# Routing weights computed on VectorE instead of GpSimd, an earlier first block, and the last product of half the slots summed in 128 columns

### Which function is being tuned?

```python
xn = layernorm(x)
# recurrence, per sequence
p = cumprod(a); p_prefix = clip(shift(p), 1e-7)
h = p_prefix * cumsum(normed_x / p_prefix)
# experts
logits = xn @ gate_w + gate_b
topv, topi = top_k(logits, 2); probs = softmax(topv)
for e in range(8):
    we = sum(probs * (topi == e))
    z = (xn @ w1[e] + b1[e]) * (xn @ w2[e] + b2[e])
    s = silu(z @ wg[e] + bg[e])
    out += we * (s @ w3[e] + b3[e])
result = x + h + out
```

### Which lines change?

The routing weights of all blocks are computed on VectorE, in the three instructions that blocks 0 to 6 had; GpSimd's `weigh` and the semaphore `s_lead` go. In the last product, the first 128 slots of a block get three products of 128 columns each into one sum, where a product of 256 columns made two sums that VectorE added; the second 128 slots stay as they were. ScalarE's and VectorE's preparations for the recurrence are put in another order, so that step 0 stands ahead of the square roots and of the last part of the block table, rows of the first blocks are loaded earlier, and 20 products of TensorE that nothing reads (`WARM`) go.

```diff
@@ sync: bring_rows and the start
-                    if not at.static or at.plus(k - 4) >= FIRST:
-                        sp.wait_ge(s_lead, at.plus(k - 3))
...
+            for j in range(2):
+                bring_rows(At(0, j), 0)
             sp.wait_ge(s_wl, E)
             sp.wait_ge(s_ball, 1)
             bring_first(At(0, 0), 0)
-            for j in range(2):
-                bring_rows(At(0, j), 0)
+            bring(At(0, 0))
@@ gpsimd
-            def weigh(k):
...
             for j in range(NBLK):
                 at = At(j // BODY, j % BODY)
-                if FIRST <= j + 4 < NBLK:
-                    weigh(j + 4)
                 pool.wait_ge(s_y, j + 1)
@@ scalar
+            def squares(b):
+
+                part = slice(place(b * TIME), place(b * TIME) + TIME)
+                eng.wait_ge(s_wl, E - 1 if b == 0 else E)
+                eng.wait_ge(s_dec, b + 1)
+                a.activation(mult[:, b * TIME:(b + 1) * TIME], decay[:, part], ACT.Square).then_inc(s_a2, 1)
...
                 if at.has(0):
-                    if at.static and at.plus(0) < FIRST:
-                        eng.wait_ge(s_xl, at.plus(1))
-                    else:
-                        eng.wait_ge(s_lead, at.plus(1))
+                    eng.wait_ge(s_xl, at.plus(1))
                     a.activation(wtanh[:, at.slot(0, RING), :], pairs[:, at.slot(0, RING), :, 0], ACT.Tanh, scale=0.5).then_inc(s_wtanh, 1)
...
             step(At(-1, BODY - 1))
+            squares(1)
+            powers(3)
+            squares(2)
+            squares(3)
+            step(At(0, 0))
             for b in range(BATCH):
@@ vector: step
-                    if at.static and at.plus(1) < FIRST:
-                        if at.has(-3):
-                            eng.wait_ge(s_y, at.plus(-2))
+                    if at.has(-3):
+                        eng.wait_ge(s_y, at.plus(-2))
+                    if at.has(1):
                         routed = xg[:, s, :, P:ROW]
-                        v.scalar_tensor_tensor(chosen[:], routed[:, :, 3:4].broadcast_to((P, HALVES, 2)), of[:, at.plus(1):at.plus(1) + 1],
+                        v.scalar_tensor_tensor(chosen[:], routed[:, :, 3:4].broadcast_to((P, HALVES, 2)), of[:, at.plus(1):at.plus(1) + 1] if at.static else of[:, bass.ds(at.plus(1), 1)],
                                                routed[:, :, 0:2], ALU.is_equal, ALU.mult).then_inc(s_chosen, 1)
...
                     eng.wait_ge(s_yhi, at.plus(-1))
-                    for h in range(HALVES):
+                    for h in range(1, HALVES):
                         to = y[:, at.slot(-2, RING), h, :]
@@ vector: after the first stage
             step(At(-1, BODY - 1))
-            for q in range(4):
-                clips(0, q)
+            enqueue(len(UPDATES) - 1)
+            below(0)
+            below(1)
+            table(len(UPDATES) - 1)
+            below(2)
+            below(3)
             for j in range(FIRST):
                 step(At(j // BODY, j % BODY))
+                if j == 0:
+                    for q in range(4):
+                        clips(0, q)
@@ tensor
-            spread(len(UPDATES) - 1)
...
-            for n in range(WARM):
-                t.matmul(p_s2[:], ident[:].bitcast(BF16)[:, 0:P], sel[:, 0:4 * P], start=True, stop=True)
...
-                            t.matmul(both.rearrange("p (q c) -> p q c", q=2), sh[:, k, slots], w3t[:, 2 * k:2 * k + 2, bass.ds(e, P)],
-                                     start=k == 0, stop=False)
+                            if h == 0:
+                                t.matmul(high, sh[:, k, slots], w3t[:, 2 * k, bass.ds(e, P)], start=k == 0, stop=False)
+                                t.matmul(high, sh[:, k, slots], w3t[:, 2 * k + 1, bass.ds(e, P)], start=False, stop=False)
+                            else:
+                                t.matmul(both.rearrange("p (q c) -> p q c", q=2), sh[:, k, slots], w3t[:, 2 * k:2 * k + 2, bass.ds(e, P)],
+                                         start=k == 0, stop=False)
...
+            step(At(-1, BODY - 1))
+            step(At(0, 0))
+            spread(len(UPDATES) - 1)
```

More of the change, by code:

```diff
@@ L64 @@
 PADT = TIME + 1
-WARM = 20
 LN_EPS, CLIP = 1e-5, 1e-7
@@ L450, in _ @@
             sp.reg_load(experts[1:], eoff[0:1, 0:BODY])
-            steps(sp, bring, range(0, FIRST), range(LOOPED, NBLK))
+            steps(sp, bring, range(1, FIRST), range(LOOPED, NBLK))
             for i in range(RING):
@@ L660, in _ @@
                     gates(q)
+                if g == 4:
+                    powers(0)
                 if g + 2 < CHUNKS:
@@ L663, in _ @@
                     to_xnT(g + 2)
[L664 to L671, removed]
+                if g == 5:
+                    powers(1)
+                if g == 6:
+                    squares(0)
+            powers(2)
             def step(at):
                 if at.has(0):
-                    if at.static and at.plus(0) < FIRST:
-                        eng.wait_ge(s_xl, at.plus(1))
-                    else:
-                        eng.wait_ge(s_lead, at.plus(1))
+                    eng.wait_ge(s_xl, at.plus(1))
                     a.activation(wtanh[:, at.slot(0, RING), :], pairs[:, at.slot(0, RING), :, 0], ACT.Tanh, scale=0.5).then_inc(s_wtanh, 1)
@@ L727, in _ @@
             a.activation(spt[:, 0:1], one[:], ACT.Silu)
-            steps(eng, step, range(0, FIRST), range(LOOPED, NBLK + 2))
+            steps(eng, step, range(1, FIRST), range(LOOPED, NBLK + 2))
             orr = out.rearrange("b (c p) h -> p (b c) h", p=P)
@@ L947, in _ @@
                     softplus()
-                if g + 1 in UPDATES:
+                if g + 1 in UPDATES[:-1]:
                     enqueue(UPDATES.index(g + 1))
@@ L953, in _, with below @@
                     gated((3, 4, 6).index(g))
-            table(len(UPDATES) - 1)
-            for b in range(BATCH):
+            def below(b):
                 part = slice(b * TIME, (b + 1) * TIME)
@@ L1162, in _ @@
                     pe.wait_ge(s_ball, 1)
+                if g in (4, 5):
+                    turn(g + 2)
                 for q in PRODUCTS[g]:
                     gates(q)
-                if g + 2 < CHUNKS:
+                if g < 4:
                     turn(g + 2)
-            spread(len(UPDATES) - 1)
+            pe.wait_ge(s_logits, CHUNKS)
             pe.wait_ge(s_const, 1)
-            pe.wait_ge(s_gate, 2 * GQ)
-            for n in range(WARM):
-                t.matmul(p_s2[:], ident[:].bitcast(BF16)[:, 0:P], sel[:, 0:4 * P], start=True, stop=True)
-            pe.wait_ge(s_table, 4 * len(UPDATES))
             pe.wait_ge(s_bparts, 32)
@@ L1246, in _ @@
             pe.sem_inc(s_Th, 2)
+            step(At(-1, BODY - 1))
+            step(At(0, 0))
+            spread(len(UPDATES) - 1)
+            pe.wait_ge(s_gate, 2 * GQ)
+            pe.wait_ge(s_table, 4 * len(UPDATES))
             load(0)
             cols = loaded(FIRST - 2)
-            for j in range(-1, FIRST):
+            for j in range(1, FIRST):
                 step(At(j // BODY, j % BODY), cols[j - 2] if j >= 2 else None, load_next=FIRST - 2 if j == FIRST - 1 else None)
```

### What did one profiled run look like?

How to read it: one execution, slowest core, us unless ns; L and a number is a source line. 1 busy time by engine, 2 the same in 40 slices (tenths; PEclk the granted TensorE clock), 3 DMA queues, 4 the chain that set the end, 5 groups by cost and what they waited for, 6 DMA issues and landing times.

```text
span 315.7 us, 6730 instructions
## 1 busy us (share of the span) xinstructions
PE 231.2 (73%) x1632; PEld 200.9 (64%) x1633; DVE 235.7 (75%) x796; ACT 202.5 (64%) x513; POOL 220.0 (70%) x316
## 2 busy tenths in 40 slices
PE   0574683861829899998989989898889898997400
PEld 0452443440318898987888979787789787886400
DVE  4499988987556986888888778787778676775481
ACT  4727575588594678867777568667566677685300
POOL 8427877877777847777677767776767677767750
PEclk9999587867887999999999979999999999998755
DMA  5934744125875886987768687887966968859996
GB/s 140 274 119 135 209 139 135 34 93 161 249 262 176 297 287 251 348 292 267 269 222 321 206 258 267 225 311 275 246 235 248 272 238 266 272 199 221 304 267 155
DMA packets 63353, 72.16 MB, mean 229 GB/s; under 512 B 12330, under 2 KB 51277, under 8 KB 63328
## 3 DMA queue, kind: packets, MB, share of 16 engines
q1 hardware_dynamic: 49616, 59.13, 56.7%
q0 software_dynamic: 8768, 10.63, 13.2%
q10 hardware_dynamic: 4944, 2.12, 2.5%
HBM read 18.96 MB, written 12.75 MB: 100 GB/s over the span
## 4 chain that ended last, share of the span: by engine, by line
POOL 38%; issue 23%; DMA 3%; POOLq 1%; PE 1%; DVE 1%; ACT 1%
POOL expert_rows L571 17%; POOL pairs L556 4%; POOL flag L552 4%; POOL slot_rows L536 4%; POOL both L554 3%; POOL idx L560 3%; POOL mult L580 3%; DMA mult<-L_attn_x 3%; POOLq L571 1%; DVE mult L1006 0%; POOLq L147 0%; PE bank L1236 0%; PE bank L1191 0%; PE bank L1193 0%; ACT rows L685 0%
## 5 line engine op out<-in xcount | busy, mean ns | idle before, releaser
L571 POOL DMA_INDIRECT expert_rows<-rows,idx x78 | 82.1, 1052 | 46.9 <-POOL idx L560 23.6
L536 POOL DMA_INDIRECT slot_rows<-rows,posu x64 | 71.8, 1121 | 25.2 <-issue 18.9
L1016 DVE SCALAR_TENSOR_TENSOR rows<-bank,bst,rows 128x256 f32<-128x256 f32 x78 | 34.1, 478 | 32.2 <-ACT rows L685 32.1
L1191 PE MATMUL bank<-xh,w 128*128 128x256 f32 x156 | 48.1, 308 | 11.3 <-DVE xl L1033 10.1
L1191 PE MATMUL bank<-zh,wgs 128*128 128x256 f32 x156 | 48.0, 308 | 1.2 <-DVE zl L1036 1.2
L1236 PE MATMUL bank<-w3t,sh 128*128 x156 | 42.4, 338 | 6.2 <-issue 4.0
L1192 PE MATMUL bank<-zh,wgs 128*128 128x256 f32 x156 | 44.6, 286 | 0.0
L1193 PE MATMUL bank<-xl,w 128*128 128x256 f32 x156 | 44.6, 286 | 0.0
L1193 PE MATMUL bank<-zl,wgs 128*128 128x256 f32 x156 | 44.5, 286 | 0.0
L1192 PE MATMUL bank<-xh,w 128*128 128x256 f32 x156 | 44.5, 285 | 0.0
L1191 PEld LDWEIGHTS bank<-xh,w 128*128 128x128 f32 x156 | 30.2, 194 | 16.9 <-DVE rows L1016 7.4
(11 more groups left out here) (179 smaller groups left out, 619.0 us busy)
## 6 DMA issues: line engine op xcount, KB each, us to landing
w<-wt SPq DMA_DIRECT2D x39, 512.0 KB
wgs<-wt SPq DMA_DIRECT2D x39, 512.0 KB, 3.4
rows<-slot_rows SPq DMA_DIRECT2D x39, 132.0 KB, 2.8
mult<-L_ffn_w SPq DMA_DIRECT2D x24, 128.0 KB, 3.1
rows<-L_attn_x SPq DMA_DIRECT2D x8, 256.0 KB, 5.8
mult<-L_ffn_wg SPq DMA_DIRECT2D x8, 256.0 KB, 3.5
mult<-L_attn_x POOLq DMA_DIRECT2D x8, 256.0 KB, 6.0
gx<-expert_rows SPq DMA_DIRECT2D x8, 256.0 KB, 5.1
```

Source lines behind the costliest of these rows:

```text
L536: g.indirect_dma_start(out=slots_dram, in_=rows[:, c, :], in_offset=None, out_offset=bass.IndirectOffsetOnAxis(ap=posu[:, c, k:k + 1], axi ...
L571: g.indirect_dma_start(out=ys_dram, in_=y[:, at.slot(0, RING), h, :], in_offset=None, out_offset=bass.IndirectOffsetOnAxis(ap=idx[:, at.sl ...
L1016: last = v.scalar_tensor_tensor(z[:, f, :], p_x2[:, f * BLK:(f + 1) * BLK], bst[:, at.slot(0, RING), KF + f:KF + f + 1], x1s[:, f, :], ALU ...
L1191: t.matmul(dst, w_hi, hi, start=start, stop=False)
```

### How long did it take before?

| | |
|---|---|
| median of 3 runs | 317.79 us (317.65 to 318.87) |
| the profiled execution | 317.58 us, its span 315.7 us |
| TensorE busy | 231.2 us, 73% |
| VectorE busy | 235.7 us, 75% |
| ScalarE busy | 202.5 us, 64% |
| GpSimd busy | 220.0 us, 70% |
| chain that ended last | GpSimd 38%, issue 23% of the span |

### Faster or slower?

Faster: a run takes 5.8% less time than it did.

The changed kernel takes 300.12 us (median of 4 runs, 299.87 to 301.12); beside it the kernel before takes 318.33 us (317.65 to 321.33). The ratio is 0.942, 95% interval 0.935 to 0.948. The execution shown here took 301.12 us, the longest of the four; its span is 299.1 us, where that of the kernel before was 315.7 us.

A forecast was written before the change was run, and what follows sets the result against it. GpSimd was taken to pace the kernel before, TensorE and VectorE the changed one. Block 9 at 131 us plus 29 blocks of 4.75 us gives 269; with an unchanged tail 300 us, 8 times in 10 between 293 and 308.

The forecast's parts named there:

- What paced the kernel before: From the ninth block on, GpSimd's two scatters and four small weighing instructions pace the kernel before, 5.19 us a block.
- ScalarE's wait for the weighing: In the kernel before, ScalarE waits 1.51 us for GpSimd's weighing before its first work on a block.
- The pace after: With the weighing off GpSimd, TensorE and VectorE pace the blocks: about 4.75 us each.
- one term that does not show: Two more TensorE products a block add 0.24 us to about 4.5 us.
- nearly even: Per block VectorE gains three weighing instructions, 0.40 us, and loses one add of about 0.3 us.
- stretch a step to 5.5 us: Counter-case: VectorE's added instructions before the next block's first products lengthen each block, ending at about 321 us; no separate chance.
- The start: Block 9's first ScalarE work comes at 131 us instead of 136.3; the earlier first block buys little by itself.
- The step that failed: Four result buffers hold the early blocks until scatters leave after GpSimd's dispatch; first buffer free near 120.5 us.
- The sum: Block 9's start plus 29 blocks: 131 + 29 x 4.75 = 269 us instead of 286.9, 18 us less in all.
- The tail: The stretch after block 38's first ScalarE work stays as long as before.

### Why was the prediction right, and where two of its terms were off?

**What paced the kernel before: right, and the cause of the gain.** The prediction said that GpSimd, with two scatters and four small dependent instructions a block, paced the blocks. Moving the weighing (each slot's weight and target row) to VectorE in the otherwise unchanged kernel took 317.08 us to 300.82 us; putting it back on GpSimd in the changed kernel gave 317.43 us. That is the main cause: 16.3 of some 18 us. The mechanism is GpSimd's time. When GpSimd executed four such instructions on data that nothing reads and no engine waited for them, the kernel took 312.01 us: GpSimd came late with the scatters, and the four result buffers filled up. With the real weighing put back the median was 5.4 us longer still. In the traces of these two GpSimd has a cycle of 5.10 and 5.27 us a block with no long wait for another engine in either, and over 20 blocks that gives the 3.4 us by which the profiled executions differ. So ScalarE's wait for the weighing, which the prediction named, shows that GpSimd is late; nothing in these traces shows it to cost more than that.

**The pace after: 0.08 us too long, with one term that does not show.** The prediction took 4.5 us a block from a stretch in which GpSimd did not hold the kernel back, added 0.24 us for two more products, and called VectorE nearly even: 4.75 us. Measured from block 9 to block 38: 4.67 us. The term that does not show is the 0.24 us: with the wide product put back for the first half of the slots, so two products fewer and one add of VectorE more a block, the pace was also 4.67 us. About 0.17 us a block come on top of the 4.5 us with or without these products; whether VectorE's added work makes them was not isolated. The three weighing instructions cost VectorE about what was read for blocks 0 to 6, 0.40 us; the timeline of the changed kernel has them from 203.95 to 204.33, 0.38 us.

```profile
203.95 0.20 DVE L1014 SCALAR_TENSOR_TENSOR chosen<-rows,of 128x4 f32<-128x4 f32 x1
...
204.18 0.16 DVE L1017 SCALAR_TENSOR_TENSOR pairs<-chosen,rows 128x2 f32<-128x2 f32 x1
...
204.26 0.15 DVE L1018 SCALAR_TENSOR_TENSOR idx<-chosen,rows 128x2 uint32<-128x2 f32 x1
...
204.33 0.42 DVE L1019 TENSOR_TENSOR xl<-bank,xh 128x256 fp32r<-128x256 f32 x1
```

They lie between a block's multiplication and the operand of the next block's first products, where the prediction feared that they could stretch a step to 5.5 us. They did not: even with both adds left on VectorE the step was 4.67 us.

**The start: wrong by 4 us.** The prediction put block 9's first ScalarE work at 131 us instead of 136.3, since the first result buffer would come free near 120.5 us. It came at 134.90; in the kernel before the trace has it at 135.46. The step that failed is the estimate that only the four buffers hold the early blocks back. No wait of ScalarE for a buffer shows between 92 and 135 us. The early blocks are held earlier, by memory: the result buffer shares the memory of the token rows, and the kernel lets ScalarE write block 0's result only when GpSimd's dispatch, which scatters the rows to the table sorted by expert, has read the rows there. The timeline of the changed kernel has that wait:

```profile
104.49 0.63 ACT L691 ACTIVATE rows<-bank,wsel 128x128 f32<-128x128 f32 x2 [6.94 <-DMA slot_rows<-rows,posu]
```

ScalarE, whose program has block 3 behind block 0's result, stood for 6.94 us before that result and started block 3 at 105.52 us, where the kernel before had it at 106.50. So 13 of the 14 us by which block 0 was earlier were gone by block 3. TensorE stood nearly idle meanwhile and then was granted the lower of its two clock levels, 1.2 of 2.4 GHz. Two windows of the changed kernel: the stretch, its length, busy us (instructions) of TensorE, weight loads, VectorE, ScalarE and GpSimd, the granted clock as a share of the full one, then DMA share and GB/s:

```profile
101.00:107.00 6.00, 0.40 (x2) 0.41 (x3) 1.69 (x5) 2.51 (x9) 4.78 (x5) 0.64 0.58 191
107.00:113.00 6.00, 5.90 (x29) 5.74 (x29) 4.08 (x14) 3.03 (x9) 4.09 (x5) 0.51 0.16 54
```

From 107 to 113 us the kernel before ran 50 products at full clock; the changed one ran 29 at 0.51, and by block 5 its lead was gone. The kernel with the same start and the weighing back on GpSimd shows the stretch with hardly any such wait:

```profile
100.83 0.62 ACT L717 ACTIVATE rows<-bank,wsel 128x128 f32<-128x128 f32 x2 [0.65 <-DMA slot_rows<-rows,posu]
...
115.63 0.22 ACT L685 ACTIVATE wtanh<-pairs 128x2 f32<-128x2 f32 x1
```

```profile
107.00:113.00 6.00, 6.00 (x55) 6.00 (x55) 4.29 (x13) 4.71 (x13) 2.32 (x3) 1.00 0.72 238
```

There TensorE kept the full clock, and block 6 started at 115.63 us instead of 120.89, even a little ahead of the 116.75 that the forecast implies (131 less three blocks of 4.75). In the other two kernels with the new start the wait was 2.67 and 5.02 us, and block 9 came at 133.10 and 135.24. So its length differs from execution to execution, and the 4 us hold for the one profiled here; why it differs was not isolated.

**The sum.** The late block 9 cost 3.9 us against the forecast, and 29 blocks of 0.08 us gave 2.3 us back: block 38 starts at 270.3 us where 269 was forecast. The tail, 28.8 us against 28.9 before, was as long as assumed. That the median of 300.12 us meets the forecast of 300 so closely is luck: two errors of opposite sign nearly cancel.

### What carries over to other kernels?

Look for the engine that hardly ever waits for another one in the stage that matters, not for the one with the largest busy share. Between 142 and 242 us of the kernel before the busy times (instructions) were, in the order TensorE, weight loads, VectorE, ScalarE, GpSimd:

```profile
142.00:242.00 100.00, 88.85 (x707) 83.17 (x705) 80.08 (x203) 70.69 (x212) 72.23 (x119) 0.98 0.78 259
```

GpSimd, at 72%, set the pace, and work moved from it to VectorE, at 80%, shortened the block by 0.55 us. The Trainium skill, in "Perfetto Trace Analysis", section "Identifying the Most-Contended Engine", takes the engine with the highest occupancy as the most contended one; by these shares that would not be GpSimd, and here the measurement decides. From block 13 to block 33 about 1.3 us of GpSimd's 5.26 us a block lay in gaps between its own instructions, none over 1.04 us: they are not busy time, but they are part of its cycle. And an earlier start is worth only what the next shared resource lets through: check which memory the first result is written to before it is counted.

### What did the runs show of the hardware that was not expected?

A GpSimd instruction on four numbers per partition took 0.20 us in one block and 0.72 us in another. The timeline of the kernel before, GpSimd and VectorE, at the longer one:

```profile
206.56 0.68 DVE L1049 TENSOR_TENSOR sl<-rows,sh 128x512 fp32r<-128x512 f32 x1
206.57 0.72 POOL L554 TENSOR_TENSOR both<-rows,flag 128x4 f32<-128x4 f32 x1
```

The two begin and end together; the same GpSimd instruction at 202.06, while VectorE was idle, took 0.20 us. The Trainium skill, in "GPSIMD Engine Reference", section "Key points", says that GpSimd shares its SBUF interfaces (SBUF is the on-chip memory) with VectorE and contends with VectorE instructions that have two SBUF inputs. The trace agrees with that: the VectorE instruction here reads two tiles of SBUF. That this sharing is what makes the real weighing longer than the one on unread data is not shown.
